# Convolving every fourth w1 tile by taps on ScalarE and VectorE, with the maxima and w2 two steps later

### What does this kernel compute?

```python
def act_quant(x):      # per token, to integers in -128..127
    scale = 127.0 / clip(max(abs(x), axis=-1), 1e-05)
    return clip(round(x * scale), -128, 127) / scale
def weight_quant(w):   # whole matrix, to -1, 0, 1
    scale = 1.0 / clip(mean(abs(w)), 1e-05)
    return clip(round(w * scale), -1, 1) / scale

h = einsum('bsd,hd->bsh', act_quant(x), weight_quant(w1))   # 1024 -> 4096
h = depthwise_conv1d(h, conv_w, padding 1) + conv_b         # 3 taps along the sequence
h = silu(h)
return einsum('bsd,hd->bsh', act_quant(h), weight_quant(w2))  # 4096 -> 1024
```

### Which lines change?

Chunks with k % 4 == 3 (`tapped`) get no diagonal products. ScalarE multiplies the bf16 chunk by the first tap into an f32 buffer Yr (`tap0`), VectorE adds the second and third tap (`taps`, two 128x256 operations, the second waiting on a semaphore of the first, placed after the next chunk's `evac`), and silu reads Yr. Silu of a tapped chunk is issued one step later, just ahead of that of the next chunk. The PSUM bank of a tapped chunk is given back after `evac`. GpSimd still builds all diagonals. LAG goes from 7 to 9: `extremes`, `combine`, `chain`, `s2_copy`, `hmul`, the w2 matmuls and `final` all move two steps later, which puts `final` at hc 9.

```diff
--- before.py
+++ after.py
@@ -762,6 +762,9 @@
     f_w1mm = sem("f_w1mm")
     f_h = sem("f_h")
     f_conv = sem("f_conv")
+    f_tap0 = sem("f_tap0")
+    f_tap1 = sem("f_tap1")
+    f_tap2 = sem("f_tap2")
     f_silu = sem("f_silu")
     f_mx = sem("f_mx")
     f_max = sem("f_max")
@@ -776,7 +779,7 @@
     T = S // 256
     KS = T * 32
-    LAG = 7
+    LAG = 9
     HB = 44
 
@@ -791,6 +794,16 @@
     m_no = {e: n for n, e in enumerate(m_order)}
     MN = len(m_order)
+
+    def tapped(k):
+        return k % 4 == 3
+
+    def taps_to(k):
+        return (k + 1) // 4
+
+    def convs_to(k):
+        return k + 1 - taps_to(k)
+
     def w2_at(k):
         m = k - 32 - LAG
         if m % 32 == 0 or not 0 <= m < KS:
@@ -816,6 +829,7 @@
             w2r = alloc("c_w2r", [128, 32 * 1024], F8)
             dgb = alloc("c_dg", [128, 32 * 384], BF16)
             Hr = alloc("c_H", [128, 4 * 258], BF16)
+            Yr = alloc("c_Y", [128, 2 * 256], F32)
             Hb2 = alloc("c_H2", [128, HB * 256], BF16)
             ct = alloc("c_ct", [128, 2 * 512], F32)
             hq = alloc("c_hq", [128, 4 * 512], BF16)
@@ -900,7 +914,10 @@
                     if hc == 0:
                         tensor.wait_ge(m_read, mr(("g", min(t + 1, T - 1))))
                     if k >= 3:
-                        tensor.wait_ge(f_silu, k0 + k - 2)
+                        if tapped(k - 3):
+                            tensor.wait_ge(f_h, k0 + k - 2)
+                        else:
+                            tensor.wait_ge(f_silu, k0 + k - 2)
                     if t == 0 and hc % 8 == 0:
                         tensor.wait_ge(f_w1load[hc // 8], 16 * (s + 1))
                     for fc in range(8):
@@ -960,12 +977,12 @@
                     t, hc = divmod(k, 32)
                     if k < KS:
                         w1_chunk(k)
-                    if 0 < k <= KS:
+                    if 0 < k <= KS and not tapped(k - 1):
                         conv(k - 1)
                     if 0 < t <= T:
-                        if hc == 2:
+                        if hc == 4:
                             chain_a(t - 1)
-                        if hc == 3:
+                        if hc == 5:
                             chain_b(t - 1)
                     if t + 2 < T:
                         if hc == 24:
@@ -979,12 +996,27 @@
             @blk.scalar
             def _(scalar):
+                def tap0(k):
+                    hc = k % 32
+                    n = s * KS // 4 + k // 4
+                    scalar.wait_ge(f_h, k0 + k + 1)
+                    if k >= 8:
+                        scalar.wait_ge(f_silu, k0 + k - 7)
+                    scalar.activation(Yr[:, (n % 2) * 256:(n % 2 + 1) * 256],
+                                      Hr[:, (k % 4) * 258:(k % 4) * 258 + 256], AF.Identity,
+                                      scale=cw_t[:, hc:hc + 1]).then_inc(f_tap0, 1)
+
                 def silu(k):
-                    scalar.wait_ge(f_conv, k0 + k + 1)
+                    if tapped(k):
+                        scalar.wait_ge(f_tap2, s * KS // 4 + taps_to(k))
+                    else:
+                        scalar.wait_ge(f_conv, s * (KS - KS // 4) + convs_to(k))
                     if k >= HB:
                         scalar.wait_ge(f_hmul, (k0 + k - HB) // 2 + 1)
                     sl = (k % HB) * 256
-                    scalar.activation(Hb2[:, sl:sl + 256], hps[k % 3][:, 0:256], AF.Silu,
+                    n = s * KS // 4 + k // 4
+                    src = Yr[:, (n % 2) * 256:(n % 2 + 1) * 256] if tapped(k) else hps[k % 3][:, 0:256]
+                    scalar.activation(Hb2[:, sl:sl + 256], src, AF.Silu,
                                       bias=cb_t[:, k % 32:k % 32 + 1]).then_inc(f_silu, 1)
                 def magic(j, i):
@@ -1006,10 +1038,16 @@
                     magic(j, 1)
                     rnd(j, 0)
                     rnd(j, 1)
-                for k in range(KS + 1):
+                for k in range(KS + 2):
                     t, hc = divmod(k, 32)
-                    if k > 0:
+                    if k < KS and tapped(k):
+                        tap0(k)
+                    if 0 < k <= KS and not tapped(k - 1):
+                        if k > 1 and tapped(k - 2):
+                            silu(k - 2)
                         silu(k - 1)
+                    if k == KS + 1:
+                        silu(KS - 1)
                     if t + 2 < T:
                         if hc in (20, 21):
                             magic(t + 2, hc - 20)
@@ -1115,6 +1153,19 @@
                     vector.wait_ge(f_w1mm, k0 + k + 1)
                     vector.tensor_mul(Hr[:, (k % 4) * 258:(k % 4 + 1) * 258], hps[k % 3][:, 0:258],
                                       G1[t % 4][:, :]).then_inc(f_h, 1)
+
+                def taps(k):
+                    hc = k % 32
+                    n = s * KS // 4 + k // 4
+                    y = Yr[:, (n % 2) * 256:(n % 2 + 1) * 256]
+                    vector.wait_ge(f_tap0, n + 1)
+                    vector.scalar_tensor_tensor(y, Hr[:, (k % 4) * 258 + 1:(k % 4) * 258 + 257],
+                                                cw_t[:, 32 + hc:33 + hc], y,
+                                                ALU.mult, ALU.add).then_inc(f_tap1, 1)
+                    vector.wait_ge(f_tap1, n + 1)
+                    vector.scalar_tensor_tensor(y, Hr[:, (k % 4) * 258 + 2:(k % 4) * 258 + 258],
+                                                cw_t[:, 64 + hc:65 + hc], y,
+                                                ALU.mult, ALU.add).then_inc(f_tap2, 1)
                 def extremes(k):
                     n = (k0 + k) // 2
@@ -1212,13 +1263,15 @@
                     if fin_t >= 0:
                         final(fin_t, 2)
                         final(fin_t, 3)
-                    if k % 2 == 1 and 3 <= k < KS + 3:
-                        extremes(k - 3)
-                    if hc == 1 and 0 < t <= T:
+                    if 0 < k <= KS and tapped(k - 1):
+                        taps(k - 1)
+                    if k % 2 == 1 and 5 <= k < KS + 5:
+                        extremes(k - 5)
+                    if hc == 3 and 0 < t <= T:
                         combine(t - 1)
-                    if hc == 2 and 0 < t <= T:
+                    if hc == 4 and 0 < t <= T:
                         chain(t - 1)
-                    if hc == 3 and 0 < t <= T:
+                    if hc == 5 and 0 < t <= T:
                         s2_copy(t - 1)
                     m = k - 32 - LAG + 2
                     if m % 2 == 0 and 0 <= m < KS:
```

### What did one profiled run look like?

One profiled execution on the slowest core, in us unless ns is written; L12 is line 12 of the kernel. 1 busy time (PEld: TensorE's weight loads), 2 busy tenths in 40 slices (PEclk: granted clock), 3 DMA queues, 4 the chain that ended last, 5 costly groups with the idle time before them and its releaser, 6 DMA issues. The chain is left out here.

```text
span 2595.7 us, 49055 instructions; the slowest of 8 cores (2583.0 to 2595.7 us)
## 1 busy us (share of the span) xinstructions
PE 2168.7 (84%) x16884; PEld 1294.2 (50%) x16884; DVE 1385.5 (53%) x3132; ACT 990.2 (38%) x1306; POOL 416.8 (16%) x431
## 2 busy tenths in 40 slices
PE   1698777888847999999975989998884799999998
PEld 0244333344435666666632444544443566666664
DVE  2463634322356777776654554332235577777666
ACT  0057455677522222222200246777752222222220
POOL 1000388078571000000000000000007200000000
PEclk9898889899978999999996999998996899999999
DMA  8434766155330000000014100002113000000000
GB/s 182 73 124 139 231 207 217 60 176 173 125 130 1 17 7 12 18 17 18 17 36 159 33 18 17 2 1 74 42 50 130 1 18 1 18 18 18 17 17 33
DMA packets 53099, 171.67 MB, mean 66 GB/s; under 512 B 6720, under 2 KB 15040, under 8 KB 49088
## 3 DMA queue, kind: packets, MB, share of 16 engines
q1 hardware_dynamic: 37232, 105.10, 12.6%
q10 hardware_dynamic: 14112, 54.53, 6.6%
q0 software_dynamic: 1520, 8.91, 2.3%
HBM read 145.97 MB, written 33.55 MB: 69 GB/s over the span
## 5 line engine op out<-in xcount | busy, mean ns | idle before, releaser
L547 ACT ACTIVATE b_pt<-b_lp,b_cb 128x1024 bf16<-128x1024 f32 (+3 forms) x640 | 617.5, 987 | 365.4 <-PE b_lp L454 144.7
L987 ACT ACTIVATE c_H<-c_hp,c_cb 128x256 bf16<-128x256 f32 x512 | 243.7, 476 | 824.1 <-PE c_hp L919 807.9
L907 PE MATMUL c_hp<-c_xq,c_w1r 128*128 128x258 bf16 x4096 | 547.9, 276 | 2.0 <-DVE c_g L1099 2.0
L936 PE MATMUL c_op<-c_w2r,c_hq 128*128 128x512 fp8e4 x2048 | 518.0, 380 | 6.4 <-DVE c_ob L1185 5.9
L907 PEld LDWEIGHTS c_hp<-c_xq,c_w1r 128*128 128x128 fp8e4 x4096 | 403.4, 99 | 151.7 <-issue 3.4
L471 PEld LDWEIGHTS b_av<-a_V,b_pt 128*128 128x128 bf16 x4352 | 212.4, 101 | 266.6 <-issue 205.7
L1116 DVE TENSOR_TENSOR c_H<-c_hp,c_g 128x258 bf16<-128x258 f32 x512 | 215.2, 422 | 235.9 <-PE c_hp L907 232.3
L471 PE MATMUL b_av<-a_V,b_pt 128*128 128x65 bf16 x4352 | 249.2, 198 | 100.7 <-ACT b_pt L547 89.7
L397 PE MATMUL b_f<-a_xh,x 128*128 128x512 bf16 x1024 | 276.1, 399 | 34.4 <-DVE a_Q L662 23.6
L919 PE MATMUL c_hp<-c_H,c_dg 128*128 128x256 bf16 x1536 | 252.8, 273 | 44.6 <-DVE c_H L1116 43.2
L936 PEld LDWEIGHTS c_op<-c_w2r,c_hq 128*128 128x128 bf16 x2048 | 198.2, 98 | 167.2 <-issue 21.7
(11 more groups left out here) (116 smaller groups left out, 1869.0 us busy)
## 6 DMA issues: line engine op xcount, KB each, us to landing
q_ws<-w ACTq DMA_DIRECT2D x64, 512.0 KB, 4.2
q_st<-w SPq DMA_DIRECT2D x64, 512.0 KB, 4.8
a_xt<-x SPq DMA_DIRECT2D x32, 512.0 KB, 4.7
a_xt<-x ACTq DMA_DIRECT2D x32, 512.0 KB, 3.9
out<-c_ob SPq DMA_DIRECT2D x64, 256.0 KB, 2.3
w12q_s<-q_ou SPq DMA_DIRECT2D x64, 128.0 KB, 2.4
c_w1r<-w12q_s SPq DMA_DIRECT2D x8, 1024.0 KB, 10.2
c_w2r<-w12q_s SPq DMA_DIRECT2D x4, 2048.0 KB, 22.2
```

The costliest lines, as they stand in the source:

```text
L547: scalar.activation(ptil[:, (i % 4) * 1024:(i % 4 + 1) * 1024].rearrange("p (h q) -> p h q", h=2)[:, :, o:512], Lps[:, (i % 2) * 1024:(i % ...
L907: mm = tensor.matmul(hps[k % 3][:, 0:258], w1r[:, hc * 1024 + fc * 128:hc * 1024 + (fc + 1) * 128], xq[t % 4][:, fc * 258:(fc + 1) * 258], ...
L936: mm = tensor.matmul(ops[:, b * 512:(b + 1) * 512], hq[:, q:q + 128], w2r[:, hl * 1024 + h * 512:hl * 1024 + (h + 1) * 512], start=(hl == ...
L987: scalar.activation(Hb2[:, sl:sl + 256], hps[k % 3][:, 0:256], AF.Silu, bias=cb_t[:, k % 32:k % 32 + 1]).then_inc(f_silu, 1)
```

### How fast was the old version?

| what | value |
|---|---|
| time, median of 3 (range) | 2601.25 us (2601.13 to 2602.22) |
| the profiled execution: its own time, and its span | 2597.22 us, 2595.7 us |
| busy share of the span: TensorE matmul, VectorE, ScalarE, GpSimd | 84%, 53%, 38%, 16% |
| w1 matmuls, line 907 | x4096, 752.8 to 2546.8 us |
| convolution matmuls, line 919 | x1536, 252.8 us of modelled duration |
| w2 matmuls, line 936 | x2048 |
| silu, line 987 (128x256) | x512, mean 476 ns |
| `final`, line 1185 (128x512) | mean 744 ns in 2180 to 2520 us |
| `n_amax`, line 1057 (128x1024), at hc 17 and 18 | mean 1212 ns in the same stretch |
| `hmul`, line 1164, and `hround`, line 1175 (128x512) | mean 685 and 427 ns in the same stretch |
| share of the chain of waits on GpSimd's building of the diagonals, line 870 | 2% of the span |
| mean granted TensorE clock, per core | 0.937 to 0.942 |

### Faster or slower?

Change in run time: +0.49%.

The changed kernel takes 2614.89 us (median of 6 executions, 2612.07 to 2617.55), the kernel before 2601.70 us on the same chip. The ratio is 1.0049, with a 95% interval of 1.0036 to 1.0063: about 13 us slower. The profiled execution of the changed kernel has a span of 2613.4 us.

What follows compares the result with a forecast made beforehand. TensorE was taken to set the feed-forward pace; 37 us of products saved less 20 us given back in the normalisation made 17 us less, rounded for order effects to 2587 us, 8 times in 10 between 2568 and 2607 us.

Steps and rivals of the forecast that it cites:

- The products removed: Feed-forward stages: three diagonal products take TensorE 0.33 us a chunk; dropping them for 112 counted chunks saves 37 us.
- the wait that exists before: Tiles 1 to 5, hc 15 to 19: normalisation already makes VectorE late, and TensorE waits for evac, 0.63 us in one place.
- The first tile of each stage saves nothing: First tile of each stage: GpSimd's building of diagonals still sets part of the pace, so 112 of 128 chunks count.
- VectorE's price of a tap: VectorE, per tapped chunk: two operations of 0.42 us each plus about 0.1 us waiting, 0.95 us, 7.6 us a tile.
- VectorE's idle time before `evac`: VectorE waits for w1 for 71.7 of 340 us, 14 us a tile, so on average there is room.
- The loss in the normalisation: Tiles 1 to 5, both stages: about 2.4 us more waiting a tile, 2 allowed, giving back 20 us.
- `Final`: Normalisation stretch: LAG 9 puts the 3 us of final directly ahead of three taps at hc 12 to 20.
- The tail: Ends of each stage: the later w2 only moves work from the stage's head to its tail.
- The strongest way to the other side: Ten normalisation tiles: VectorE's backlog does not drain, each loses 5 us instead of 2; about 2614 us, no separate chance.

### Why was the prediction wrong?

The main cause of the measured outcome, 13 us slower, is the two VectorE operations for each of 128 tapped chunks, in places where TensorE was already waiting for VectorE or came to wait for it. With these operations left out and the rest of the change kept, the kernel took 28 us less than before (ratio 0.9892), and the two feed-forward stages together 41.3 us less than with them. The 26 us that TensorE gained were more than spent. I had forecast 2587 us with a chance of 0.66 for faster; it took 2614.89.

The forecast was a sum of two terms: 37 us of products removed, and 20 us given back in the normalisation. The step that failed is the second one read as the whole bill: that the normalisation is the only place where the added work costs. Against the kernel before with nothing but the shift by two steps (called the shift alone below), the two feed-forward stages of the changed kernel took 15.3 us more, where the sum has 17 us less. Of these 32 us the making of the token scales has 18 (13.1 us more where its removed products should have given 4.6), the residual's `final` 7, and the first tiles, the steps without w2 work and the tails some 7. The normalisation came out as charged. In the list, hc is the number of a chunk in its tile of 32, and the taps of a chunk run one step later.

- **The products removed: right in price, too large in sum.** I counted 112 chunks at 0.33 us, 37 us. In a step bound by TensorE the price is exact: such steps went from 2.09 to 1.76 us. The w1 starts of hc 0 and 1 in tile 4, of the kernel before and of the changed one:

```profile
2263.38 1.06 PE L907 MATMUL c_hp<-c_xq,c_w1r 128*128 128x258 bf16 x8
2265.47 1.06 PE L907 MATMUL c_hp<-c_xq,c_w1r 128*128 128x258 bf16 x8
...
2277.32 1.06 PE L924 MATMUL c_hp<-c_xq,c_w1r 128*128 128x258 bf16 x8
...
2279.08 1.06 PE L924 MATMUL c_hp<-c_xq,c_w1r 128*128 128x258 bf16 x8
```

  But only 26 us came out even without VectorE's added work (1200.8 us of the stages with the shift alone, 1174.8 us with everything but the VectorE operations). Where the step ended on VectorE, the saving turned into waiting: at the chain, its two steps took 83.0 us over 14 chains with all products, and 83.1 us with those of one of the two removed; in the normalisation hc 12 to 26 of tiles 1 to 5, 348.9 against 342.3 us where four sets of products a tile should have given 13 us. I had charged the wait that exists before, 0.63 us in one place, for added work, but credited the removed work in full in the same steps. (That wait stands at hc 21 of tile 4, and not at hc 15 to 19 as I wrote.)
- **The first tile of each stage saves nothing: right, and somewhat worse.** There VectorE itself waits for GpSimd's power operation (the reciprocal root of the variance), which stands behind the building of the diagonals. The view of who waited for whom has for the kernel before, with the total, the number of times and the longest:

```profile
DVE c_ns L1038 <- POOL c_ns L863: 30.7, 6, 14.0
```

  The change made the two first tiles 3.3 us longer together, and only 0.7 us of that is left without the VectorE operations. One reason is in the steps that have no w2 work: a step whose convolution is gone took 1.53 us instead of 1.22, also with the VectorE operations left out. There ScalarE's product, which waits for the next chunk's `evac`, stands ahead of the silu that gives back a PSUM bank, and TensorE waits for that silu: 7.8 us of waiting for it over the kernel that was not there before. That this order is the reason was read from the trace and not tested by a run of its own.
- **VectorE's price of a tap: nearly right.** I estimated 0.95 us a chunk; two operations of 0.48 us and 0.1 us between them were measured, and 0.98 us from the start of the first to the next operation in the chain. VectorE's idle time before `evac`, which I gave as 14 us a tile, is 15 by its row (71.7 us over 151 chunks); neither matters for the outcome.
- **The loss in the normalisation: right in size, half right in make-up, and it was the only loss I counted.** I wrote that about 2.4 us more waiting comes to each of ten tiles, and allowed 2, "that gives back 5 x 2 x 2 = 20 us". Against the shift alone, hc 12 to 26 of these tiles took 7.1 us more though 4 x 10 sets of products of 0.33 us were gone, so 20 us were given back there. The added operations make 13.7 of them, 9.9 of these in the one step of hc 19; the other 6.6 are removed products that brought nothing. I had put it all down to added work, so the close agreement is partly luck. What failed is that these 20 us are all that is given back. The same working-out had to be done for the other places where TensorE waits for VectorE.
- **The chain of the token scales: not counted.** Its operations are a relay between VectorE and TensorE, and the taps put ahead of them on VectorE were paid in full. The taps stood right there: TensorE's wait for the scales rose from 0.70 to 1.68 us, 13 us over 14 chains (96.1 against 83.0). With nothing but the order changed, the chain ahead of the taps, the wait was 0.69 us and the stages took 12.2 us less. That is nearly the whole loss of the change against the kernel before (13.9 us).
- **`Final`: I asked the wrong question of it.** I feared its new place next to the normalisation; with the shift alone it costs nothing (96.1 against 96.7 us). What costs is a tap one step ahead of it: 103.5 us, and 102.5 us with taps of hc 7, 27 and 31 alone, against 96.8 us once the tap of hc 7 was dropped. I repeated the mistake in the run with taps of hc 7, 27 and 31, by taking a short step for a step with room.
- **The tail: said to be the head's mirror, but for one thing.** The shift took 3.5 us from tile 1 and added 3.6 us to the tail; this was right. In the changed kernel the two tails grew by 4.7 us, 1.1 more, and with taps of hc 7, 27 and 31 by 6.1; with the last chunk left untapped it was 3.6 again. By the order of the code, the last chain waits for that chunk's silu, which now stands behind the taps; this was not tested apart.

What VectorE's operations cost, changed kernel against the one without them, adds up by place to 41.3 us: chain 13.0, final 8.0, normalisation 13.7, the rest 6.6. The strongest way to the other side that I named was that VectorE's backlog does not drain between `final`, normalisation and taps, which costs 50 us in ten tiles against 37 saved and gives 2614 us. That it meets the measured time is in good part luck. The backlog did drain between `final` and the normalisation: in the changed kernel hc 12 to 14 of tile 4 took 1.76, 2.09 and 2.09 us, TensorE's own pace. And the ten tiles lost 40 us, not 50, of which 13 are the token scales, which that way did not name; the rest of the gap came from tiles outside these ten.

The Trainium skill, "Perfetto Trace Analysis", section "Identifying the Most-Contended Engine", says that TensorE's matmul busy share is no good measure of how near it is to its peak, and names two better ones, the arithmetic done as a share of the peak and the busy share of the weight loads. By the second, VectorE was the fuller engine before the change (52.7 of 70 us against 45.9 of weight loads), and moving work to it was doubtful; the outcome agrees. Where the steps are taken one by one the share is not enough: in the steps with the convolution of hc 27 or 31 TensorE did set the pace from the third tile on, and each gave its 0.33 us. The Trainium skill, "Perfetto Trace Analysis", section "Optimizing Scalar/DVE Operations", says that ScalarE and VectorE can cause bubbles on other engines without being saturated. On that the trace agrees: VectorE was busy for 57 of 70 us, and TensorE waited 66.2 us for its `evac` over the kernel.

### What carries over to other kernels?

Before work is moved from the busiest engine to one with spare time on average, go through one period step by step and mark each step by who ends its last wait: removed work is credited only in steps that the relieved engine ends, and added work is charged in full in steps that the receiving engine ends, and in the steps that lead up to them. The relay between two engines (maximum, transpose, scale, broadcast) had no slack in this kernel: 0.98 us put ahead of it cost 0.98 us, and put behind it nothing that the stages' sum shows; so try added work behind it first. Choose pieces by place before choosing their number: 30 tapped chunks in the right places made this kernel 6 us faster, 48 in the wrong ones about 7 us slower (6.9 by the stages' sum; the ratio's interval, 0.9998 to 1.0056, just includes no change), and 128 everywhere 13 us slower.

### What was not expected of the hardware?

- The VectorE operation with a scalar read from memory and two tensor inputs costs more than its length suggests: 475 and 484 ns for 256 columns, where `evac`, another two-input operation, takes 421 ns for 258 columns, and the form of the same operation with a constant takes 693 ns for 512. Whether the scalar from memory, the f32 result or the mixed types make the difference was not tried apart.
- ScalarE's silu takes 466 ns from PSUM and 510 ns from SBUF (128x256 f32 in both). Some 10 ns of the difference are not the memory: two thirds of the PSUM ones follow another ScalarE operation at once (460 ns), and those that start after idle time, as nearly all of the SBUF ones do, take 475 ns:

```profile
L1019 ACT ACTIVATE c_H<-c_hp,c_cb 128x256 bf16<-128x256 f32 x384 | 178.9, 466 | 210.8 <-PE c_hp L936 210.0
...
L1019 ACT ACTIVATE c_H<-c_Y,c_cb 128x256 bf16<-128x256 f32 x128 | 65.3, 510 | 317.0 <-DVE c_Y L1166 316.9
```
